# Production of keys, values and queries reordered in a fused attention layer

**Profile.** How to read it: one execution, slowest core, us unless ns; L and a number is a source line. 1 busy time by engine, 2 the same in 40 slices (tenths; PEclk the granted TensorE clock), 3 DMA queues, 4 the chain that set the end, 5 groups by cost and what they waited for, 6 DMA issues and landing times. The chain is left out here.

```text
span 949.2 us, 13165 instructions
## 1 busy us (share of the span) xinstructions
PE 849.8 (90%) x4752; PEld 439.0 (46%) x4752; DVE 645.3 (68%) x1042; ACT 467.4 (49%) x811; POOL 589.3 (62%) x325
## 2 busy tenths in 40 slices
PE   2984999999999999798599999999999946998598
PEld 1543444444444444354244444444444423684355
DVE  5797667777776774367767777777777465256853
ACT  1673555555555556287155555555555613435232
POOL 0483587688778869369268688778868922157400
PEclk9997999999999999899599999999999966999889
DMA  5000000000000000000000000000000003000001
GB/s 158 0 1 1 1 2 1 1 1 2 1 1 1 2 2 1 0 1 1 0 1 1 2 1 1 1 1 1 1 2 1 1 4 89 1 1 0 1 1 45
DMA packets 49451, 7.96 MB, mean 8 GB/s; under 512 B 42470, under 2 KB 47978, under 8 KB 49386
## 3 DMA queue, kind: packets, MB, share of 16 engines
q1 hardware_dynamic: 46746, 5.94, 4.2%
q10 hardware_dynamic: 2640, 1.18, 0.4%
HBM read 5.92 MB, written 1.05 MB: 7 GB/s over the span
## 5 line engine op out<-in xcount | busy, mean ns | idle before, releaser
L345 POOL TENSOR_TENSOR space<-space 128x1024 f32<-128x1024 f32 x160 | 381.4, 2384 | 56.0 <-ACT space L600 38.2
L734 DVE TENSOR_REDUCE part<-psum 128x2 f32<-128x1024 f32 x256 | 312.8, 1224 | 143.3 <-PE psum L428 143.1
L600 ACT ACTIVATE space<-psum 128x512 f32<-128x512 f32 x512 | 264.6, 603 | 178.8 <-PE psum L447 178.1
L459 PE MATMUL psum<-space,vb 128*64 128x512 f32 x1024 | 247.8, 605 | 0.0
L428 PE MATMUL psum<-kh,qh 64*128 64x512 f32 x512 | 130.8, 511 | 24.2 <-DVE part L734 18.8
L350 POOL TENSOR_TENSOR space<-space 128x1024 f32<-128x1024 f32 x30 | 71.5, 2384 | 106.9 <-DVE space L748 106.9
L428 PEld LDWEIGHTS psum<-kh,qh 64*128 64x128 f32 x512 | 49.3, 190 | 157.9 <-DVE part L734 119.2
L459 PEld LDWEIGHTS psum<-space,vb 128*64 128x64 f32 x1024 | 62.4, 136 | 106.6 <-issue 102.2
L447 PE MATMUL psum<-qh,kh 64*128 64x512 f32 x512 | 103.5, 400 | 0.0
L447 PE MATMUL psum<-ql,kh 64*128 64x512 f32 x512 | 102.5, 396 | 0.0
L447 PE MATMUL psum<-qh,kl 64*128 64x512 f32 x512 | 102.2, 395 | 0.0
(11 more groups left out here) (160 smaller groups left out, 952.6 us busy)
## 6 DMA issues: line engine op xcount, KB each, us to landing
ql<-nmx SPq DMA_DIRECT2D x256, 0.5 KB, 2.0
x<-in_L_attn_x SPq DMA_DIRECT2D x2, 512.0 KB, 7.2
w1s<-in_L_ffn_W SPq DMA_DIRECT2D x4, 256.0 KB, 2.7
w2s<-in_L_ffn_W SPq DMA_DIRECT2D x4, 256.0 KB
out<-x SPq DMA_DIRECT2D x4, 256.0 KB, 2.0
wproj<-in_L_attn_Wq SPq DMA_DIRECT2D x1, 512.0 KB, 6.1
wout<-in_L_attn_Wout SPq DMA_DIRECT2D x1, 512.0 KB, 11.4
wproj<-in_L_attn_Wkv SPq DMA_DIRECT2D x2, 128.0 KB, 7.7
```

The costliest lines, as they stand in the source:

```text
L345: pool.tensor_tensor(to, pt[0] if u == 1 else to, pt[u], ALU.add)\
L459: last = pe.matmul(outp[rows(h), :], vb[:, place(m)[1], kt, :], pt[kt][:, h, :], start=(kt == 0), stop=(kt == TILES - 1))
L600: act.activation(pt[kt][:, h, :], key_scores[kt % 2][h], ACT.Exp).then_inc(exp_made, 1)
L734: dve.tensor_reduce(to[:, half, :], scores(m, k).rearrange("p (h k) -> p h k", h=2), AX_X, ALU.max, negate=True)\
```

**Timings so far.**

- time, median of 3 runs: 949.69 us (949.35 to 950.08)
- the profiled execution: 951.04 us, span 949.2 us
- busy: TensorE / VectorE / GpSimd / ScalarE: 849.8 / 645.3 / 589.3 / 467.4 us (90 / 68 / 62 / 49%)
- GpSimd adds 128x1024 (L345): 160 times, 2384 ns each
- granted TensorE clock, mean of the span: 0.946

**Computes.**

```python
x  = x + attn(layernorm(x))            # then the other three layers
# attn: 16 heads of 64, 4 groups of keys and values
xn = layernorm(x_in) * ln_scale + ln_bias
q  = layernorm_per_head(xn @ Wq) * qn_scale + qn_bias          # 128 -> 1024
k  = layernorm_per_head((xn @ Wkv)[:256]) * kn_scale + kn_bias # 128 -> 256
v  = (xn @ Wkv)[256:]
out = softmax(q k^T * 64**-0.5) v @ Wout                       # 1024 queries x 1024 keys
```

**Change tried.** Production of a batch gets a new order. Keys and values are made first, two tiles a step (four steps, `keys_values` and `turn_keys`). Then the queries come, tile by tile: the 1024 columns for the norms (`norms`) and the 1024 that are kept (`folded`) have two banks each. In the last four tiles the maxima of the first slot (8 halves) lie between the projections, and two of the second slot behind them. The steps of the second batch's keys lie among what remains of the first batch's last slot (`add_up`, `project_out`); its queries wait for that slot's sum to be in x. ScalarE loads one table set for the whole layer: the inverse root is exp(-0.5 ln) with a Newton step on VectorE or, for the last four query tiles, on GpSimd, which also multiplies those four. High and low parts are written straight from PSUM. Folding the query weights moves to GpSimd, and so do the integer weights' conversion and the second batch's normalising. At a batch's last slot the tail is no longer added on VectorE; TensorE sums three terms instead of two.

Layout of the weights and PSUM:

```diff
-V_AT, U_AT, K_AT, Q_AT = 0, KV, KV + INNER, 2 * KV + INNER
+K_AT, V_AT, Q_AT, U_AT = 0, KV, 2 * KV, 2 * KV + INNER
...
+        k_turn_at = banks(0, 2)
+        qc_at, u_at, q_turn_at = banks(2, 2), banks(4, 2), banks(6, 2)
+        scores = banks(0, 2)
```

GpSimd, Newton's step (cut) and the multiplication for the last four tiles:

```diff
+                pool.wait_ge(qsum_made, n + 1)
+                follow(pool.tensor_scalar(q[:, 3, :], q[:, 0, :], -0.5 / DH, -0.5 * ATT_EPS, ALU.mult, ALU.add))
+                pool.wait_ge(q_guess, n + 1)
+                follow(pool.tensor_tensor(q[:, 3, :], q[:, 3, :], q[:, 2, :], ALU.mult))
...
+                for j in range(DIRECT, TILES):
+                    n = TILES * b + j
+                    rate(j, n)
+                    pool.wait_ge(u_kept, DIRECT * b + j - DIRECT + 1)
+                    pool.wait_ge(q_turned, n - 1)
+                    pool.tensor_tensor(qn[j % 2].rearrange("p (h d) -> p h d", d=DH), u_kept_at[j % 2], over_last(q_rate[:, j % 2, 4, :], DH), ALU.mult)\
+                        .then_inc(qn_last, 1)
```

TensorE:

```diff
+            def keys_values(b, s):
+                n = STEPS * b + s
+                if b and s < 2:
+                    pe.wait_ge(exp_made, 2 * TILES * SLOTS * b)
+                if s >= 2:
+                    pe.wait_ge(kn_made, n - 1)
+                    pe.wait_ge(v_made, n - 1)
+                for first, to in zip((K_AT, V_AT), kv_at(s)):
+                    for j in range(2):
+                        last = project(b, 2 * s + j, to[:, j * KV:(j + 1) * KV], first)
+                    last.then_inc(k_projected, 1)
...
+            def turn_keys(b, s):
+                n = STEPS * b + s
+                pe.wait_ge(kn_made, n + 1)
+                if s:
+                    pe.wait_ge(kh_made, n)
+                    pe.wait_ge(kl_made, n)
+                elif b:
+                    pe.wait_ge(part_made, 8 * SLOTS * b)
+                else:
+                    pe.wait_ge(xnt_made, 2)
+                for g in range(GROUPS):
...
+            def norms(b, j):
+                n = TILES * b + j
+                if j:
+                    pe.wait_ge(qsq_made, n)
+                else:
+                    pe.wait_ge(kn_made, STEPS * (b + 1) - 1)
+                    pe.wait_ge(v_made, STEPS * (b + 1) - 1)
...
+            def folded(b, j):
+                n = TILES * b + j
+                if j == 0:
+                    pe.wait_ge(kn_made, STEPS * (b + 1))
+                    pe.wait_ge(v_made, STEPS * (b + 1))
+                elif j <= DIRECT:
+                    pe.wait_ge(qn_first, DIRECT * b + j)
+                else:
+                    pe.wait_ge(u_kept, DIRECT * b + j - DIRECT)
...
+            def turn_queries(b, j):
+                n = TILES * b + j
+                if j < DIRECT:
+                    pe.wait_ge(qn_first, DIRECT * b + j + 1)
+                else:
+                    pe.wait_ge(qn_last, DIRECT * b + j - DIRECT + 1)
+                if j:
+                    pe.wait_ge(qh_made, n)
+                    pe.wait_ge(ql_made, n)
...
+                terms = [acc[n % 2]]
+                if n % SLOTS == SLOTS - 1:
+                    terms = [pt[TILES - 2], pt[TILES - 1], acc[n % 2]]
+                for k, term in enumerate(terms):
+                    if k == len(terms) - 1:
+                        pe.wait_ge(pool_added, ADDS * (n + 1))
...
+                    norms(b, j)
+                    if j == 0:
+                        turn_keys(b, STEPS - 1)
+                    if j >= DIRECT:
+                        unit_scores(SLOTS * b, 2 * (j - DIRECT))
+                    if j >= 2:
+                        turn_queries(b, j - 2)
+                    folded(b, j)
+                    extra(j)
+                    if j >= DIRECT:
+                        unit_scores(SLOTS * b, 2 * (j - DIRECT) + 1)
+                turn_queries(b, TILES - 2)
+                unit_scores(SLOTS * b + 1, 0)
+                unit_scores(SLOTS * b + 1, 1)
+                turn_queries(b, TILES - 1)
+            pe.wait_ge(ident_made, 1)
+            pe.wait_ge(xn_made[0], 1)
+            turn_x(0, 0, T)
+            pe.wait_ge(xn_made[0], 2)
+            turn_x(0, T, TILES)
+            pe.wait_ge(wk_centred, 1)
+            pe.wait_ge(wkv_in, 32)
+            pe.wait_ge(xnt_made, 1)
+            keys_values(0, 0)
+            keys_values(0, 1)
+            turn_keys(0, 0)
+            keys_values(0, 2)
+            turn_keys(0, 1)
+            keys_values(0, 3)
+            turn_keys(0, 2)
+            produce(0)
+            attention(0, 4 * SLOTS + LAG + 1)
+            keys_values(1, 0)
+            keys_values(1, 1)
+            add_up(SLOTS - 1)
+            turn_keys(1, 0)
+            keys_values(1, 2)
+            turn_keys(1, 1)
+            project_out(SLOTS - 1)
+            keys_values(1, 3)
+            turn_keys(1, 2)
+            pe.wait_ge(x_added, SLOTS)
+            produce(1)
+            attention(1, 4 * SLOTS + LAG + 9)
```

ScalarE, keys (queries alike, tile by tile; in the last four tiles it also copies the folded columns to SBUF):

```diff
+            def square_keys(b, s):
+                n = STEPS * b + s
+                act.wait_ge(k_projected, 2 * n + 1)
+                if s >= 2:
+                    act.wait_ge(ksum_made, n - 1)
+                act.activation(ksq[s % 2], kv_at(s)[0], ACT.Square).then_inc(ksq_made, 1)
+            def keep_values(b, s):
+                act.wait_ge(k_projected, 2 * (STEPS * b + s) + 2)
+                act.activation(vb[:, :, 2 * s:2 * s + 2, :], kv_at(s)[1].rearrange("p (j g d) -> p g j d", j=2, d=DH), ACT.Copy).then_inc(v_made, 1)
+            def guess_keys(b, s):
+                n = STEPS * b + s
+                r = k_rate[:, s % 2]
+                act.wait_ge(ksum_made, n + 1)
+                act.activation(r[:, 1, :], r[:, 0, :], ACT.Ln, bias=eps[:, 0:1], scale=1.0 / DH).then_inc(k_log, 1)
+                act.wait_ge(k_log, n + 1)
+                act.activation(r[:, 2, :], r[:, 1, :], ACT.Exp, scale=-0.5).then_inc(k_guess, 1)
...
+            def high_keys(b, s):
+                n = STEPS * b + s
+                act.wait_ge(k_turned, n + 1)
+                act.activation(kh[:, :, s * QB:(s + 1) * QB], k_turn_at.rearrange("p (g q) -> p g q", g=GROUPS), ACT.Copy).then_inc(kh_made, 1)
```

VectorE:

```diff
+            def newton(r):
+                link(dve.scalar_tensor_tensor(out=r[:, 3, :], in0=r[:, 0, :], scalar=DH * ATT_EPS, in1=r[:, 2, :], op0=ALU.add, op1=ALU.mult))
+                link(dve.scalar_tensor_tensor(out=r[:, 3, :], in0=r[:, 3, :], scalar=-0.5 / DH, in1=r[:, 2, :], op0=ALU.mult, op1=ALU.mult))
+                link(dve.scalar_tensor_tensor(out=r[:, 4, :], in0=r[:, 3, :], scalar=1.5, in1=r[:, 2, :], op0=ALU.add, op1=ALU.mult))
+            def sum_keys(b, s):
+                n = STEPS * b + s
+                dve.wait_ge(ksq_made, n + 1)
+                if s >= 2:
+                    dve.wait_ge(kn_made, n - 1)
+                dve.tensor_reduce(k_rate[:, s % 2, 0, :], ksq[s % 2].rearrange("p (h d) -> p h d", d=DH), AX_X, ALU.add).then_inc(ksum_made, 1)
+            def normal_keys(b, s):
+                n = STEPS * b + s
+                dve.wait_ge(k_guess, n + 1)
+                newton(k_rate[:, s % 2])
+                if s >= 2:
+                    dve.wait_ge(k_turned, n - 1)
+                pairs = [P, 2 * GROUPS, 2, DH - 1]
+                dve.tensor_tensor(kn[s % 2][:, :, :, 1:], kv_at(s)[0].rearrange("p (h d) -> p h d", d=DH)[:, :, 1:].unsqueeze(2).broadcast_to(pairs),
+                                  k_rate[:, s % 2, 4, :].unsqueeze(2).unsqueeze(3).broadcast_to(pairs), ALU.mult).then_inc(kn_made, 1)
+            def low_keys(b, s):
+                n = STEPS * b + s
+                dve.wait_ge(kh_made, n + 1)
+                at = slice(s * QB, (s + 1) * QB)
+                dve.tensor_tensor(kl[:, :, at], k_turn_at.rearrange("p (g q) -> p g q", g=GROUPS), kh[:, :, at].bitcast(F32), ALU.subtract)\
+                   .then_inc(kl_made, 1)
...
+            def normal_queries(b, j):
+                n = TILES * b + j
+                dve.wait_ge(q_guess, n + 1)
+                newton(q_rate[:, j % 2])
+                dve.wait_ge(u_projected, n + 1)
+                if j >= 2:
+                    dve.wait_ge(q_turned, n - 1)
+                dve.tensor_tensor(qn[j % 2].rearrange("p (h d) -> p h d", d=DH), u_at.rearrange("p (h d) -> p h d", d=DH),
+                                  over_last(q_rate[:, j % 2, 4, :], DH), ALU.mult).then_inc(qn_first, 1)
+            def low_queries(b, j):
+                n = TILES * b + j
+                dve.wait_ge(qh_made, n + 1)
+                at = slice(j * P, (j + 1) * P)
+                dve.scalar_tensor_tensor(out=ql[:, :, at], in0=q_turn_at.rearrange("p (h q) -> p h q", q=P), scalar=q_bias[:, 0:1],
+                                         in1=qh[:, :, at].bitcast(F32), op0=ALU.add, op1=ALU.subtract).then_inc(ql_made, 1)
...
+                    sum_queries(b, j)
+                    if j == 0:
+                        low_keys(b, STEPS - 1)
+                    if j >= DIRECT:
```

(201 more changed lines are left out.)

688 lines of the change are left out of this document (310 added, 378 removed).

**After the run.** Run time went down by 1.6%.

The changed kernel takes 935.16 us (median of 4 runs, 932.41 to 937.94), the kernel before 949.52 beside it: a ratio of 0.9841, 95% interval 0.9822 to 0.9861. It is faster by 1.6%, 14.4 us, about half of what was forecast and 1.2 us outside the range. The profiled execution took 934.55 us, 16.5 us less than the profiled one of before, so that sums from the traces come out some 2 us above the difference of the medians.

What follows compares the result with a forecast made beforehand. TensorE was taken to bound production and the parts left alone, while the passages were not bound by work. From 949.7 us, 20, 8 and 1 came off, giving 921; 1 us for stalls made 922, range 910 to 934.

Steps and rivals of the forecast that it cites:

- the passage between the two batches' attention: Batch 0's last transposed scores to batch 1's first: scores start near 448 us instead of 468, a gain of 20 us.
- the one before batch 0: Start to batch 0's first transposed scores: keys 22 us from near 17, queries 46; 86 us instead of 94.8, gaining 8.
- the term for the end of production: End of batch 1's query tiles: some 2 us for the last tile's chain through GpSimd before transposed scores start.
- the start of the keys in batch 1 and the keys: Between the batches: four key steps begin in the drain at about 383.5 us, about 4 us each on VectorE, ending near 405.
- a query tile with two maxima: Last four of eight query tiles: about 5.7 us each with two maxima, against 4.5 us of TensorE each; 41 us together.
- The other side of the forecast: All 16 query tiles run as serial chains, about 10 us instead of 5: costs 80 us, some 1000 us total; slower 3%.

**Why the forecast gain was twice the measured one.**

The prediction was 922 us, with the passage between the two batches' attention (from the start of batch 0's last transposed scores to batch 1's first) 20 us shorter, the one before batch 0 shorter by 8, 1 us less at the end and 1 us more for stalls. A slot is 4 heads by 256 queries; its row maxima come in 8 halves, of which the change puts the first slot's between the last four query tiles and two of the second slot's behind them. The direction and the place were right: the measured time is 935.2 us instead of 949.5, and the gain lies in the two passages in which TensorE waited (by the traces 11.9 and 5.05 us), while the attention of each batch keeps its 288 to 289 us.

**The main cause of the measured outcome is overlap: the work of the next stage lies in time that TensorE or VectorE waited through.** In the last query tiles it is VectorE that had time left (busy for 2.4 of 4.3 us with the maxima taken out), between the batches' attention and projections it was TensorE (busy for 7.9 of 13.1 us before). Two overlaps carry the gain. With the first slot's maxima put back behind the query tiles the kernel took 946.7 us (0.9988 of the kernel before). With the last slot of batch 0 finished before the keys of batch 1 it took 941.6 us (0.9936). With both it took 953.0 us, 1.0033 of the kernel before, so that all the rest of the change (keys in their own steps, one function table, the root by Newton, high and low parts straight from PSUM) does not pay by itself. By the traces the maxima put back cost 6.9 us ahead of batch 0 and 5.9 between the batches, the last slot finished first 7.0 between them; the rest of the change costs 2.5 us ahead of batch 0 and 1.3 between. TensorE's idle time between the batches fell from 20.7 to 10.8 us, and its busy time there by 2.0 us, with the granted clock at 0.98 instead of 0.85.

**Step that failed: the term for the end of production.** The forecast gave 2 us in batch 1, for a last chain through GpSimd, from the last work of production (the end of the first slot's last half, 444.02 in the trace) to the first transposed scores, and no term of its own in batch 0. It measured 8.35 and 7.95 us, 13.3 us above the 2 and 1 of the table below, while the two passages together fell 11 us short of the 28 forecast. The sum, piece by piece, with the measured values from the trace of the changed kernel (the 1 us of batch 0 is what its sum of 86 left over):

| piece, us | forecast, batch 1 | measured | forecast, batch 0 | measured |
|---|---|---|---|---|
| last scores (or start) to first key projection | 0.8 | 4.8 | 17 | 14.4 |
| keys, to the first query projection | 21.5 | 17.2 | 22 | 21.2 |
| eight query tiles, maxima in four | 41 | 43.2 | 46 | 46.3 |
| to the first transposed scores | 2 | 8.35 | 1 | 7.95 |
| sum | 65.3 | 73.5 | 86 | 89.8 |

What fills the 8 us is seen in the timeline of the changed kernel, batch 1:

```profile
444.81 1.07 PE L493 MATMUL psum<-ident,space 128*128 128x128 f32 x8 [0.78 <-DVE ql L967]
...
445.91 1.11 ACT L735 ACTIVATE qh<-psum,q_bias 128x1024 fp32r<-128x1024 f32 x1 [1.21 <-PE psum L493]
446.05 1.90 POOL L386 TENSOR_TENSOR space<-space,q_rate 128x1024 f32<-128x1024 f32 x1
447.06 1.28 DVE L967 SCALAR_TENSOR_TENSOR ql<-psum,q_bias,qh 128x1024 fp32r<-128x1024 f32 x1 [1.08 <-ACT qh L735]
448.26 1.21 DVE L977 TENSOR_REDUCE part<-psum 128x2 f32<-128x1024 f32 x1
...
449.53 0.51 PE L511 MATMUL psum<-kh,qh 64*128 64x512 f32 x2 [3.18 <-DVE part L977]
...
449.96 1.88 PE L493 MATMUL psum<-ident,space 128*128 128x128 f32 x8
450.08 1.23 DVE L977 TENSOR_REDUCE part<-psum 128x2 f32<-128x1024 f32 x1 [0.60 <-PE psum L511]
...
451.78 0.79 PE L511 MATMUL psum<-kh,qh 64*128 64x512 f32 x2
...
452.37 0.62 PE L531 MATMUL psum<-qh,kh 64*128 64x512 f32 x2
```

Tile 6 is transposed (444.81), ScalarE takes its high part (445.91), VectorE its low part (447.06) and then the first maximum of the second slot (448.26). That maximum frees the only pair of banks for the second half (449.53), behind which in TensorE's order stand tile 7's transposes (449.96) and the next half (451.78), and behind that the transposed scores. GpSimd's product for tile 7 starts at 446.05 and is done at 447.95, two microseconds before it is used. The forecast had named the wrong chain: made twice, 1.9 us more, that product shifted the first scores by 0.4 us and the time not measurably (0.9858 of the kernel before). With the two maxima cut to 0.29 us the scores came 1.5 and 0.8 us earlier; the rest of the chain stays, and no run takes it out as a whole. By the Trainium skill, PSUM — Partial Sum Buffer, section Engine vs sequencer instructions, matmuls start and complete in program order. The trace agrees, as the transposed scores, whose operands were placed by about 448 us (the last maximum of their slot ended at 445.98 and the DMA that places it takes 2.0 us), start only at 452.37, behind the half of another slot.

**That mark is still not the whole price.** With the first two tiles of scores moved ahead of these maxima they came 2 us earlier, and the time stayed (935.7 us, 0.987). The second group came no earlier, since it stands behind two more maxima on the same banks. In the changed kernel it starts 5.5 us behind the first; later groups are some 4.2 us apart. Batch 0's attention is 1.2 us longer than before, and that lies here: its third group comes 10.7 us behind the first, 9.0 before (in batch 1 10.6 and 10.7).

**Steps that were mis-sized and cancel: the start of the keys in batch 1 and the keys.** The forecast let them begin 0.8 us behind the last scores. TensorE still had the last products with the values (3.65 us) and an output projection (1.04 us) to do, so that 4.8 us passed. That is work, not a wait, and stood in the trace before. The keys themselves went faster than forecast (17.2 instead of 21.5 us), which gave those 4 us back: 22.3 us forecast for the two and 22.0 measured, by luck.

**Step that held: a query tile with two maxima is not hidden for free.** Forecast were 5.7 us, measured 5.92, against 4.31 with the maxima taken out. The cycle of a tile in the changed kernel:

```profile
437.61 0.50 PE L511 MATMUL psum<-kh,qh 64*128 64x512 f32 x2 [0.33 <-DVE part L977]
...
438.04 1.98 PE L420 MATMUL psum<-wproj,xnt 128*128 128x512 f32 x4
...
439.96 0.50 PE L511 MATMUL psum<-kh,qh 64*128 64x512 f32 x2
440.06 1.02 ACT L710 ACTIVATE space<-psum 128x1024 f32<-128x1024 f32 x1 [1.27 <-PE psum L420]
...
441.12 1.22 DVE L949 TENSOR_REDUCE q_rate<-space 128x16 f32<-128x1024 f32 x1 [1.05 <-ACT space L710]
...
442.26 1.21 DVE L977 TENSOR_REDUCE part<-psum 128x2 f32<-128x1024 f32 x1
...
443.52 0.51 PE L511 MATMUL psum<-kh,qh 64*128 64x512 f32 x2 [0.33 <-DVE part L977]
```

One half of the scores (437.61), the norms' projections in the 1.98 us behind it, the next half (439.96) with the square on ScalarE (440.06), the sum on VectorE (441.12), then the maximum (442.26), whose end allows the next half (443.52): 5.91 us along that chain. TensorE is hardly waiting in it, though. Windows over this tile, and over the same one with the maxima taken out (length, busy us of PE, PEld, DVE, ACT, POOL, granted clock):

```profile
437.61:443.52 5.91, 5.59 (x20) 2.56 (x20) 4.83 (x6) 3.57 (x6) 2.98 (x6) 1.00 0.03 0
```

```profile
436.73:441.04 4.31, 4.31 (x19) 2.35 (x17) 2.41 (x2) 3.46 (x6) 2.98 (x7) 1.00 0.00 0
```

Of the 1.6 us that the two halves add to a tile, 1.3 are TensorE's own work, as it was busy all the time without them, and only 0.3 are waits. Four such tiles give back 6.4 us a batch. Before, the passage had 16.5 us of nearly bare maxima (451.60 to 468.14, TensorE busy for 7.1 of them); after, these 6.4 and a larger part of the 8.35 stand in their place.

**The other side of the forecast, every query tile as one serial chain of 10 us, did not come.** With the maxima taken out of production a tile took 4.31 us, so that the squares of one tile, the product of another and transposes of a third do overlap.

**One function table.** In the kernel before, ScalarE loads a table four times in this layer, among them 1.28 us ahead of batch 1's first root; the changed kernel loads one. The Trainium skill, ScalarE: Activation LUTs, section What ACT_TABLE_LOAD costs, puts a load at about 1283 ns; the traces agree (1283 ns mean). No run isolates it, and with both overlaps undone it was not enough to pay for the rest.

**What to carry to other kernels.**

When a change moves work into a wait, cost the new seam as carefully as the old gap: list, in each engine's program order, what stands between the last work of one stage and the first of the next, and count every buffer that exists once. Here 16.5 us of maxima moved under production came back as 6.4 us of longer tiles, mostly because TensorE had no idle time there to give, and 8 us of tail. When two stages overlap, take the start of the second from the last instruction of the engine they share, and not from the mark at which the first stage seems to end.

**What the hardware showed that was not expected.**

- Small operations on GpSimd are cheap here: 0.20 to 0.22 us for 128x16 float32, four of them one after the other in 1.1 us. The product of 128x1024 with a per-head factor took 1.90 us, the add of two full 128x1024 operands 2.38 us in the same kernel. A power of 128x8 took 1.64 to 1.73 us.
- Eight float32 transposes of 128x128 took 1.04 to 1.09 us within production's query tiles at a granted clock of 1.00. The last eight of a batch took 1.49 us in batch 0 and 1.88 in batch 1, where TensorE had stood idle for 3.2 us just before but for one half of the scores. Over those of batch 1 the granted clock is 0.54, which is nearly all 1.2 GHz:

```profile
449.96:451.84 1.88, 1.88 (x12) 1.55 (x10) 1.38 (x2) 0.00 (x0) 0.00 (x0) 0.54 0.00 0
```

The idle time in this passage is paid twice in this way.
